# Twenty-four more dummy transpositions on TensorE, ahead of two layer norms of a transformer stack on eight cores

## The chip, the cores and the metric

The kernel runs on one Trainium2 chip, on all 8 cores, which are two dies of four (cores 0 to 3 and 4 to 7). Each core works on its own four of the 32 sequences, with no traffic between cores, so all cores run the same program on different data. The time is that of the device in microseconds (us) for the slowest core. TensorE's clock has two levels here, 1.2 and 2.4 GHz; the profile gives the granted clock of a stretch as a share of the higher one.

## The reference, cut to what matters

Activations `x` have the shape (32, 64, 256), the context too. Everything is fp32.

```python
# layer 0: narrow heads (16 heads of 16)
ln_out = layernorm(hidden_states, ln1_s, ln1_b)          # norm 1
q, k, v = split(ln_out @ w_qkv + b_qkv, 3)
x = hidden_states + ctx(q, k, v, ltor_mask) @ w_ao + b_ao
ln_out = layernorm(x, ln2_s, ln2_b)                      # norm 2
x = x + ctx(ln_out @ w_q + b_q, *split(encoder_states @ w_kv + b_kv, 2), cross_mask) @ w_co + b_co
x = x + gelu(layernorm(x, ln3_s, ln3_b) @ w1 + b1) @ w2 + b2   # norm 3
# layer 1: wide heads (16 heads of 128), twice against the same context
h = _layer_norm(x, ln1_scale, ln1_offset)                # norm 4
x = x + _cross_attention(h, xf_1, wq1, bq1, wk1, bk1, wv1, bv1, wo1, bo1, bias_k1, bias_v1)
h = _layer_norm(x, ln2_scale, ln2_offset)                # norm 5
x = x + _cross_attention(h, xf_2, wq2, bq2, wk2, bk2, wv2, bv2, wo2, bo2, bias_k2, bias_v2)
h = _layer_norm(x, ln_mlp_scale, ln_mlp_offset)          # norm 6
return x + gelu(h @ w_fc1 + b_fc1, approximate=False) @ w_fc2 + b_fc2
```

A wide cross attention projects h to q (256 to 16 heads of 128) and the context to k and v, adds one learned key and value, takes the softmax over 65 keys, and projects the heads back to 256.

## The kernel before, in words

Each core has 256 tokens (4 sequences of 64). Tiles have 128 partitions: tokens in two tiles (t = 0, 1), the 256 channels in two parts (p = 0, 1). Weights come in 44 units of 512 KB. SyncE loads each into `stage`; ScalarE rounds it to its high half `ring_hi` (L511), and GpSimd subtracts to get the low half `ring_lo` (L467, a few on VectorE, L641). A product of fp32 accuracy is then three products of halves (hi·hi, hi·lo, lo·hi), made by `three_halves` (L254), so a 256 by 256 projection of one pair of heads is 12 matmuls of 128x256. Results go to one of three PSUM banks called `fill`. A step K, V or Q of a pair of heads fills such a bank ("a fill" below); K and Q are evacuated by ScalarE (L567), V by VectorE (L741). Scores go to `S`, the transposed probabilities to `PT`, the context to `C`, and the output projection sums in `acc`.

The order of all work is one hand-made list, `STEPS`. Every engine walks through it and does its own share of each step, with semaphores between engines; an engine never leaves its own order. `layer_steps` gives the base list; a table `FILLS_BEFORE` puts the K and V fills, which need only the context, ahead of named steps; `SPLITS_BEFORE` places the splits of weight units; `WARM_BEFORE` places dummy work.

A norm is four steps, numbered from 0, so the fourth norm has n = 3. In ("add", n-1) VectorE adds `acc` to x (L780) and makes the moments (L610, L614, L618); in ("stats", n) GpSimd takes the power -1/2 (L477); in ("z", n) VectorE makes z = (x - mean) · rstd, one instruction for each token tile t (L648); in ("turn", n) TensorE transposes z in four 128x128 transpositions (L868), two for t = 0 and two for t = 1, each pair as soon as its z is there. Then ScalarE and VectorE apply scale and offset and split the result in two halves `hT_hi` and `hT_lo` (L522, L527, L659, L664), which the Q fills read.

At the fourth norm the list reads: add 2, stats 3, K 9, V 9, z 3, V 10, two splits, turn 3, K 10, Q 0, Q 1, S 0, S 1. At the fifth: out 7, add 3, stats 4, three splits, z 4, K 13, V 13, one split, turn 4, K 14, Q 8, Q 9, S 8. So from the end of each turn three fills, 36 matmuls, lead to the first scores.

A step ("warm", st, count) on TensorE is `count` transpositions of the identity `ident` into `PT` (L859). They read only constants, nobody reads their result, and they wait for nothing. Before the change there are four: 13 ahead of the first turn, 8 ahead of K0, 23 ahead of the sixth turn, and 9 ahead of the first step of the last MLP: 53 transpositions.

Of the kernel before, what the change touches and what calls it, by code (L numbers as in the profile page):

```python
# [55 lines left out]
SELF, CROSS = 1, 2  # L56
# [62 lines left out]
def placed(steps, items, before):  # L119
# [46 lines left out]
}  # L166

WARM_BEFORE = {
    ("turn", 0): 13, ("K0", SELF): 8, ("turn", 5): 23, ("up", 1, 0): 9,
}  # L170

SHIFTED_BY_DVE = {
# [943 lines left out]
```

## Time and profile before

| | us |
|---|---|
| median of three runs | 234.1 (233.99 to 234.94) |
| the profiled execution | 233.11 |
| its span, slowest core (cores 1 and 6) | 231.2 |
| its span, fastest core (core 0) | 226.9 |
| TensorE busy, core 6 | 203.9 (88%), 1709 matmuls |
| VectorE, ScalarE, GpSimd busy, core 6 | 144.0, 137.1, 112.3 |
| all DMA traffic, core 6 | 27.70 MB, mean 120 GB/s |

The profile is one execution, seen core by core; where no core is named it is core 6, one of the two slowest. A span runs from the first to the last instruction of a core. A busy share says how full an engine is on average, not what a stage waits for; that is read from the idle time before an instruction and from the chain of work that ended last. The duration of a matmul is modelled and contains its latency, so starts per microsecond say more on its pace than durations do.

### The profile page before, as it was taken

To read this page: it belongs to the slowest core of one execution; us is meant where nothing else is said; L and a number is where in the kernel's file an instruction comes from. 1 tells how busy PE (TensorE), PEld (TensorE's weight loads), DVE (VectorE), ACT (ScalarE), POOL (GpSimd) and SP (SyncE) were. 2 spreads that over 40 slices of the span, in tenths; PEclk is the share of its full clock that TensorE was granted. 3 is DMA by queue.
4 is the path that set the end of the run, shared out by engine and by line. 5 is a ranking of instruction groups with operands and counts; after the bars stand their busy time and mean duration, and the time that the engine had idled before them with its cause. 6 is when DMAs were issued, how large, how long until landed. Compare 5 with 4: busy or idle time off the path is not lost.

```text
span 231.2 us, 4357 instructions; the slowest of 8 cores (226.9 to 231.2 us)
## 1 busy us (share of the span) xinstructions
PE 203.9 (88%) x1709; PEld 192.4 (83%) x1709; DVE 144.0 (62%) x312; ACT 137.1 (59%) x274; POOL 112.3 (49%) x65
## 2 busy tenths in 40 slices
PE   0776967998998989996999999995999999989994
PEld 0775867998978989995899999994999998878893
DVE  3186945556889666898257565538266667645572
ACT  2356277544676738942669787694436978642730
POOL 3257466923440675599005553478920258046600
PEclk9979996799999999998899999999799999999999
DMA  3994996200862272978402335214750241000001
GB/s 103 209 319 110 210 359 215 92 3 0 229 227 91 94 186 86 240 214 222 146 3 63 121 95 181 84 44 147 191 174 10 84 112 72 1 3 0 1 3 45
DMA packets 8437, 27.70 MB, mean 120 GB/s; under 512 B 928, under 2 KB 2144, under 8 KB 8416
## 3 DMA queue, kind: packets, MB, share of 16 engines
q1 hardware_dynamic: 8368, 27.39, 40.4%
q8 instruction: 14, 0.23, 0.5%
q14 instruction: 7, 0.06, 0.1%
q10 hardware_dynamic: 48, 0.02, 0.0%
HBM read 27.13 MB, written 0.28 MB: 119 GB/s over the span
## 4 chain that ended last, share of the span: by engine, by line
PE 56%; DVE 13%; ACT 10%; DMA 9%; POOL 6%; issue 3%; SPq 1%; DVEq 0%; ACTq 0%
PE fill L254 28%; PE acc L254 11%; DMA stage<-in_w_units 8%; PE C L987 5%; ACT ring_hi L511 4%; POOL ring_lo L467 4%; PE S L966 3%; DVE z L648 3%; DVE probs L758 2%; PE C L920 2%; PE fill L928 2%; POOL rstd L477 2%; PE PT L976 2%; DVE x_sb L780 2%; ACT scores L551 1%
## 5 line engine op out<-in xcount | busy, mean ns | idle before, releaser
L467 POOL TENSOR_TENSOR ring_lo<-stage,ring_hi 128x1024 fp32r<-128x1024 f32 x39 | 94.5, 2437 | 91.5 <-ACT ring_hi L511 91.5
L511 ACT ACTIVATE ring_hi<-stage 128x1024 fp32r<-128x1024 f32 x44 | 45.7, 1058 | 11.7 <-DMA stage<-in_w_units 11.6
L254 PE MATMUL fill<-hT_hi,ring_hi 128*128 128x256 f32 x108 | 33.9, 317 | 3.1 <-POOL ring_lo L467 2.5
L254 PE MATMUL fill<-hT_hi,ring_lo 128*128 128x256 f32 x108 | 32.0, 299 | 0.0
L254 PE MATMUL fill<-hT_lo,ring_hi 128*128 128x256 f32 x108 | 29.4, 296 | 0.1
L254 PEld LDWEIGHTS fill<-hT_hi,ring_hi 128*128 128x128 f32 x108 | 22.4, 208 | 4.7 <-POOL ring_lo L467 2.7
L567 ACT ACTIVATE kT<-fill,bk_rel 128x256 f32<-128x256 f32 x32 | 13.4, 472 | 20.4 <-PE fill L254 20.4
L765 DVE SCALAR_TENSOR_TENSOR ctxT_lo<-C,small_sb,ctxT_hi 128x256 fp32r<-128x256 f32 x32 | 14.0, 479 | 17.2 <-ACT ctxT_hi L587 17.1
L254 PEld LDWEIGHTS fill<-hT_hi,ring_lo 128*128 128x128 f32 x108 | 22.5, 209 | 0.0
L254 PE MATMUL fill<-c_hi,ring_hi 128*128 128x256 f32 x68 | 20.5, 301 | 1.8 <-issue 1.5
L254 PEld LDWEIGHTS fill<-hT_lo,ring_hi 128*128 128x128 f32 x108 | 21.0, 206 | 0.5 <-DVE hT_lo L664 0.3
L254 PE MATMUL fill<-ring_hi,c_hi 128*128 128x256 f32 x68 | 21.0, 308 | 0.0
L254 PE MATMUL acc<-ring_hi,ctxT_hi 128*128 128x256 f32 x72 | 20.0, 300 | 0.0
L254 PE MATMUL fill<-ring_hi,c_lo 128*128 128x256 f32 x68 | 19.8, 291 | 0.0
L254 PE MATMUL fill<-ring_lo,c_hi 128*128 128x256 f32 x68 | 19.8, 290 | 0.0
L254 PE MATMUL fill<-c_hi,ring_lo 128*128 128x256 f32 x68 | 19.7, 290 | 0.0
L254 PE MATMUL fill<-c_lo,ring_hi 128*128 128x256 f32 x68 | 19.7, 290 | 0.0
L254 PE MATMUL acc<-ring_lo,ctxT_hi 128*128 128x256 f32 x72 | 18.8, 282 | 0.0
L987 PE MATMUL C<-blocks,v 128*128 128x128 f32 x128 | 17.2, 277 | 1.2 <-ACT blocks L581 1.1
L567 ACT ACTIVATE q<-fill,small_sb 128x256 f32<-128x256 f32 x32 | 13.4, 471 | 6.9 <-PE fill L254 6.7
L987 PEld LDWEIGHTS C<-blocks,v 128*128 128x128 f32 x128 | 15.6, 191 | 1.8 <-ACT blocks L581 1.8
L581 ACT ACTIVATE blocks<-PT 64x256 f32<-64x256 f32 x32 | 12.1, 377 | 6.9 <-PE PT L976 6.6
(97 smaller groups left out, 497.4 us busy)
## 6 DMA issues: line engine op xcount, KB each, us to landing
stage<-in_w_units SPq DMA_DIRECT2D x44, 512.0 KB, 5.3
bv_rel<-bv_scratch SPq DMA_DIRECT2D x4, 512.0 KB, 7.0
rows_sb<-in_rows SPq DMA_DIRECT2D x1, 896.0 KB, 11.3
x_sb<-in_x SPq DMA_DIRECT2D x1, 256.0 KB, 3.0
heads<-in_cT SPq DMA_DIRECT2D x1, 256.0 KB, 11.5
out<-x_sb SPq DMA_DIRECT2D x2, 128.0 KB, 1.8
small_sb<-in_small SPq DMA_DIRECT2D x1, 188.0 KB, 3.9
masks<-in_masks SPq DMA_DIRECT2D x1, 160.0 KB, 11.1
```

The source lines that it names most:

```text
L254: done = pe.matmul(out, weights(a, part), moving(b, part), start=(first and n == 0), stop=(last and n == len(products) - 1))
L467: pool.tensor_tensor(lo[:, :], raw(key[0])[:, :], hi[:, :].bitcast(F32), ALU.subtract).then_inc(unit_lo[False].sem, 1)
L477: pool.tensor_tensor(rstd[:, t:t + 1], rstd[:, t:t + 1], power[:, t:t + 1], ALU.pow).then_inc(rstd_done.sem, 1)
L511: act.activation(unit(u)[0][:, :], raw(u)[:, :], ACT.Copy).then_inc(unit_hi.sem, 1)
L567: last = act.activation(dst[:, odd, :], filled(st)[:, odd * T:(odd + 1) * T], ACT.Identity, bias=bias)
L581: last = act.activation(blocks[g % 2][part, :, :, part].rearrange("p e t q -> p t e q"), pt[part, :, :, :], ACT.Copy)
L648: dve.tensor_scalar(z[:, t, :], x[:, t, :], mv[:, t, 0:1], rstd[:, t:t + 1], ALU.subtract, ALU.mult)\
L758: dve.tensor_tensor(by_seq(probs[i][:, :]), e[i][:, :, 0:SEQ], total[i][:, :].unsqueeze(2).to_broadcast([P, B, SEQ]), ALU.mult).then_inc(p ...
L765: dve.scalar_tensor_tensor(ctxT[g % CTX_SLOTS][1][:, odd, :], C[:, odd * T:(odd + 1) * T], col("xv1", 2 * g + odd), ctxT[g % CTX_SLOTS][0] ...
L780: dve.tensor_tensor(x[:, t, :], acc[:, t * D:(t + 1) * D], x[:, t, :], ALU.add).then_inc(x_added.sem, 1)
L966: last = pe.matmul(by_key(st)[odd * SEQ:(odd + 1) * SEQ, b, 0:SEQ], q[g % Q_SLOTS][:, odd, tok], kT[g % KV_SLOTS][:, odd, tok], start=True ...
L987: last = pe.matmul(C[:, first:first + P], v[g % KV_SLOTS][:, t, odd * HD1:(odd + 1) * HD1], blocks[g % 2][:, odd, t, :], start=True, stop= ...
```

## The change

`WARM_BEFORE` gets two more entries: 12 transpositions of the identity for ("turn", 3) and 12 for ("turn", 4), the turns of the fourth and the fifth norm.

```diff
 WARM_BEFORE = {
-    ("turn", 0): 13, ("K0", SELF): 8, ("turn", 5): 23, ("up", 1, 0): 9,
+    ("turn", 0): 13, ("K0", SELF): 8, ("turn", 3): 12, ("turn", 4): 12, ("turn", 5): 23, ("up", 1, 0): 9,
 }
```

`schedule` puts a warm step straight ahead of its turn, and then the K and V fills of `FILLS_BEFORE` between the two. So where the dummies really stand is seen in TensorE's order. At the fourth norm they stand behind V 9 and ahead of V 10 (the rows "fill<-ring_..., c_..." are a V fill, context as weights):

```order
 L254 MATMUL fill<-ring_lo,c_hi 128x256
 L254 MATMUL fill<-ring_hi,c_lo 128x256
+L859 MATMUL PT<-small_sb 128x128 x12
 L254 MATMUL fill<-ring_hi,c_hi 128x256
 L254 MATMUL fill<-ring_lo,c_hi 128x256
```

Nothing is taken out; V 10's 12 matmuls and the turn's transpositions follow the dummies. At the fifth norm the dummies stand behind the last output product of the layer (out 7, into `acc`) and ahead of K 13 and V 13:

```order
 L254 MATMUL acc<-ring_lo,ctxT_hi 128x256
 L254 MATMUL acc<-ring_hi,ctxT_lo 128x256 x2
+L859 MATMUL PT<-small_sb 128x128 x12
 L254 MATMUL fill<-c_hi,ring_hi 128x256
 L254 MATMUL fill<-c_lo,ring_hi 128x256
```

Here two fills, 24 matmuls, lie between the dummies and the turn. The orders of VectorE, ScalarE, GpSimd and SyncE are unchanged.

## Rows read from the trace of the kernel before

**Rows 1.** Page: head, and clock in 40 slices (tenths of full speed)
```profile
span 231.2 us, 4357 instructions; the slowest of 8 cores (226.9 to 231.2 us)
...
PEclk9979996799999999998899999999799999999999
```

**Rows 2.** The cores: span and mean granted TensorE clock
```profile
core 3: 229.9 us, clock 0.962
...
core 6: 231.2 us, clock 0.963
core 7: 229.1 us, clock 0.968
```

**Rows 3.** Chain that ended last, core 6: start us, us, what
```profile
106.65 0.61 DVE v L741
...
107.31 6.09 PE fill L254 x36
...
161.84 6.06 PE fill L254 x36
...
216.47 4.30 PE fill L254 x32
```

**Rows 4.** Stretch of core 6: busy (count) of five engines, PEclk, DMA, GB/s
```profile
109.00:110.00 1.00, 1.00 (x7) 1.00 (x7) 0.09 (x1) 0.41 (x2) 1.00 (x1) 0.50 0.82 311
```

**Rows 5.** Stretches of core 6, fifth norm
```profile
164.00:165.00 1.00, 1.00 (x7) 1.00 (x6) 0.00 (x0) 0.84 (x2) 1.00 (x1) 0.50 0.53 53
```

**Rows 6.** Timeline, core 6, TensorE: start us, us, what [idle before it <-releaser]
```profile
106.71 0.44 PE L868 MATMUL fill<-small_sb,z 128*128 128x128 f32 x2 [2.03 <-DVE z L648]
...
113.31 0.69 PE L966 MATMUL S<-kT,q 128*64 128x64 f32 x16
...
161.25 0.44 PE L868 MATMUL fill<-small_sb,z 128*128 128x128 f32 x2 [2.37 <-DVE z L648]
...
167.84 0.69 PE L966 MATMUL S<-kT,q 128*64 128x64 f32 x16
```

**Rows 7.** Timeline of core 7, TensorE
```profile
106.18 0.44 PE L868 MATMUL fill<-small_sb,z 128*128 128x128 f32 x2 [2.03 <-DVE z L648]
...
111.35 0.69 PE L966 MATMUL S<-kT,q 128*64 128x64 f32 x16
...
159.27 0.44 PE L868 MATMUL fill<-small_sb,z 128*128 128x128 f32 x2 [2.37 <-DVE z L648]
```

**Rows 8.** Stretch 104 to 112, core 6 and then core 7
```profile
104.00:112.00 8.00, 5.81 (x34) 5.30 (x33) 4.94 (x7) 2.11 (x6) 6.13 (x4) 0.79 0.85 224
...
104.00:112.00 8.00, 5.81 (x56) 5.17 (x54) 4.52 (x6) 3.17 (x8) 5.63 (x3) 1.00 0.93 250
```

**Rows 9.** Timeline of core 3, TensorE
```profile
106.82 0.44 PE L868 MATMUL fill<-small_sb,z 128*128 128x128 f32 x2 [2.03 <-DVE z L648]
...
111.99 0.69 PE L966 MATMUL S<-kT,q 128*64 128x64 f32 x16
```

**Rows 10.** Stretch 158 to 168, core 7 (last of eight such rows)
```profile
158.00:168.00 10.00, 8.56 (x67) 8.13 (x68) 4.57 (x9) 3.89 (x9) 9.36 (x5) 0.83 0.54 161
```

**Rows 11.** Timeline of core 6, TensorE, sixth norm
```profile
210.62 2.67 PE L859 MATMUL PT<-small_sb 128*128 128x128 f32 x23
213.59 0.41 PE L868 MATMUL fill<-small_sb,z 128*128 128x128 f32 x2 [0.31 <-DVE z L648]
```

**Rows 12.** Timeline of core 6, GpSimd and VectorE, fifth norm
```profile
158.71 9.39 POOL L467 TENSOR_TENSOR ring_lo<-stage,ring_hi 128x1024 fp32r<-128x1024 f32 x4
158.77 2.42 DVE L648 TENSOR_SCALAR z<-x_sb,mv,rstd 128x256 f32<-128x256 f32 x1 [0.45 <-POOL rstd L477]
```

**Rows 13.** Z on VectorE, the whole span: ns min/median/max, first and last start
```profile
L648 DVE TENSOR_SCALAR z<-x_sb,mv,rstd x12: 411/414/2428, 5.3 to 213.9; 128x256 f32<-128x256 f32 x12
```

**Rows 14.** Timeline of core 6, ScalarE, fifth norm
```profile
161.62 0.56 ACT L522 ACTIVATE hT_hi<-fill,small_sb 128x256 fp32r<-128x256 f32 x1 [2.65 <-PE fill L868]
```

**Rows 15.** Stretches of core 6, sixth norm
```profile
214.00:215.00 1.00, 0.64 (x7) 0.64 (x7) 0.47 (x2) 0.27 (x1) 0.61 (x1) 1.00 0.00 0
```

## The prediction

> **What bounds the kernel now.** I read the page first, then the core list, the chain that ended last, and the two turns themselves microsecond by microsecond. Its head gives spans from 226.9 to 231.2 us, and its clock line shows a few slices below full; the change lies by two of them [rows 1]. All eight cores do the same amount of work, yet the slowest decides the time: core 6 has 231.2 us, cores 3 and 7 have 229.9 and 229.1 [rows 2].
>
> The chain [rows 3] is the same at the fourth and at the fifth norm. The output sums end, VectorE makes the moments, GpSimd the reciprocal root, VectorE z; from 107.31 and from 161.84 on the chain is 36 fill matmuls of TensorE, one after the other. They take 6.09 and 6.06 us, 0.169 us each. At the sixth norm 32 such fills take 4.30 us, 0.134 us each, although these too wait for the halves of hT. So the fills behind the fourth and the fifth turn are slow, and they are on the path.
>
> Why they are slow stands in the microsecond stretches. From 109 to 110 TensorE is fully busy with 7 matmuls at a granted clock of 0.50 (1.2 GHz), and the same holds from 164 to 165 [rows 4, 5]. Ahead of both it had stood idle for the second half of z: 2.03 us at the fourth turn and 2.37 us at the fifth [rows 6]. The low clock comes after the idle stretch, when the real work has begun.
>
> **What a low clock costs here.** One term of the sum can be read without a model, since two cores escaped. From the second pair of turn transpositions to the first score matmul, core 6 needs 113.31 - 106.71 = 6.60 us at the fourth norm, with the low clock [rows 6]. Core 7 had the same 2.03 us of idle time but kept the clock at 1.00 over the stretch from 104 to 112, where core 6 reads 0.79 [rows 7, 8]; it needs 111.35 - 106.18 = 5.17 us. Core 3 needs 111.99 - 106.82 = 5.17 us too [rows 9]. So one spell of low clock costs **1.43 us**. At the fifth norm core 6 needs 167.84 - 161.25 = 6.59 us [rows 6] for the same 36 fills, so the same 1.43 us is lost there. No core escaped at this norm: the eight rows of the stretch from 158 to 168 all read 0.83, and the last of them stands for them [rows 10].
>
> **What the change adds.** It adds 24 transpositions of the identity into PT, 12 for each turn, nothing else; VectorE, ScalarE, GpSimd and the queues keep their order. Their price is from the sixth norm, where 23 of them take 2.67 us [rows 11], 0.116 us each; 12 cost 12 x 0.116 = **1.39 us** of TensorE. They don't stand in the gap itself: one fill (12 matmuls) is behind them at the fourth norm and two at the fifth, so these fills and the first pair of transpositions come 1.39 us later, and the wait for z gets shorter by as much: 2.03 - 1.39 = 0.64 us is left at the fourth, 2.37 - 1.39 = 0.98 us at the fifth.
>
> What hides them is that wait, and it does not depend on TensorE. The second z takes 2.42 us, where the middle one of the twelve takes 0.41 [rows 12, 13]: it starts at 158.77, just behind a split subtraction of GpSimd that began at 158.71 [rows 12], and ends with it. All that leads there (the sum in acc, the moments, the root) stands ahead of the dummies or doesn't wait for them. So the price on the path is nothing as long as more than 1.39 us of idle time is left; without this cover it would be up to 2 x 1.39 = 2.78 us.
>
> Who waits for the delayed fills? VectorE takes the V fill only behind z, at 106.65 in the chain [rows 3]; TensorE had computed it before the wait of 2.03 us began, so 1.39 us later is still in time, and the fifth norm is alike. ScalarE takes the K fill at the fifth norm 1.39 us later, then a split, then hT; it stood idle for 2.65 us before hT [rows 14], so this stays hidden. The next fill after the turn waits for the bank of the V fill, which VectorE frees behind z as before. Each of these I cost at nothing.
>
> **What the change removes.** If TensorE has work in the stretch that is now idle, the clock should not fall behind it. The nearest row is the sixth norm, which already has 23 dummies: the wait for the first z there is 0.31 us, and the granted clock at 214 to 215 is 1.00 [rows 11, 15]. Between that case and the current one lies what is left after the change, 0.64 and 0.98 us. Cores 3 and 7 kept the full clock with even the whole 2.03 us, so even the present idle time passes without a fall on some cores, and 1.39 us less should do so on all. Bounds for each norm are therefore nothing gained (the clock falls all the same) and 1.43 us gained; I take 1.43 us twice, because it lies nearest to the rows with a short wait.
>
> A rule of the Trainium skill speaks against this. "TensorE: Matmul & The Clock Gate", section "Part 4: PE-mode transpose", says that transpositions don't count as activity in the way matmuls do, and that the full clock doesn't engage for them. By that rule both spells stay. The row of the sixth norm disagrees: its turn has little but 23 transpositions ahead of it, and the clock stays at 1.00 [rows 11, 15]. But the trace has no sixth norm without them.
>
> What is late next, once the spells are gone? Behind the fills the scores wait for ScalarE's evacuation of q. On core 7, which had no spell at the fourth norm, the whole 1.43 us stayed won up to the fifth: the fifth turn's second pair of transpositions comes 159.27 - 106.18 = 53.09 us after the fourth's there, and 161.25 - 106.71 = 54.54 us after it on core 6, 1.45 us more [rows 6, 7]. I read from this that no other engine and no transfer takes the gain back on the way.
>
> **The sum.** By core, taking from each span 1.43 us for each spell it had at these norms: core 6 goes to 231.2 - 2.86 = 228.3 us; core 3, with one spell, to 229.9 - 1.43 = 228.5; core 7 to 229.1 - 1.43 = 227.7 [rows 2]. The slowest core is then at 228.5, 2.7 us less than now. In another execution the slowest core is more likely one that had both spells, so I take 2.8 us. The profiled execution took 233.11 us, 1.9 us over its span and 1.0 us below the median of 234.1. Against its own time this gives 233.1 - 2.8 = 230.3 us; against the median, which is what is compared, 234.1 - 2.8 = **231.3 us**, 1.2% faster. What the change leaves alone moves single executions too: the three timed and the profiled one lie between 233.11 and 234.94.
>
> **The rivals.**
> - One norm only. The fifth has 0.98 us of wait left and two fills between the dummies and the gap; there, or on the slowest core alone, the clock may still fall. For it: all eight cores fell there, and the price of failure on one core is the whole gain of that norm, since the slowest sets the time. Against it: 0.98 us is under half of what cores 3 and 7 outlived. Time: 234.1 - 1.43 = 232.7 us.
> - The dummies don't hold the clock: they run, the idle time becomes shorter, and both spells stay. The rule above says this. The low clock would still come after the wait, so nothing on the path changes: 234.1 us.
> - Slower: the cover is gone. The mechanism is the second z. If GpSimd's subtraction starts after z has begun, z takes 0.41 us [rows 13], the second pair could go 2.0 us earlier, and the dummies stand in its way. It decides from the point at which less than 1.39 us of idle time is left. Cost: up to 2.78 us if the clock falls anyway, 236.9 us at the worst, and 235.5 us for one norm. Against it: the wait is 2.03 us on cores 3, 6 and 7 alike [rows 6, 7, 9], and what sets it, the order on GpSimd, is not touched.
>
> **How the numbers follow.** I give the forecast 0.83, one norm only 0.07, no effect 0.06, slower 0.04. The range reaches from 230.2 (both spells gone in an execution with few early ones) to 232.9, which takes in the case of one norm; what lies above it has 0.10. About 0.5%, 1.2 us, is what a measurement of this kernel can tell from no change. Faster by more than that are the forecast and nearly all of the one-norm case, 0.88; within it 0.08; slower 0.04.
>
> **What would show it.** In the profile after, the granted clock at the fourth and fifth turn should read 1.00 on all cores, with no microsecond of 7 matmuls behind the turn; the chain's two stretches of 36 fills should take 4.6 us each, not 6.1; the wait for z should read about 0.6 and 1.0 us, and the group of dummies 77 in place of 53. The second z should still take 2.4 us. Wrong would be: a clock of 0.50 after either turn (the second rival), no wait for z at all (the third), or a new wait of TensorE between the two norms that takes back what the fills won.

## The result, and the profile after

| | median us (runs) | kernel before beside it | ratio, 95% interval |
|---|---|---|---|
| first comparison | 230.46 (4) | 234.05 (4) | 0.9856 [0.981, 0.9903] |
| repeated, beside the second group of runs | 230.44 (12) | 232.17 (17) | 0.9902 [0.9865, 0.994] |

The change makes the kernel about 1% to 1.4% faster; 231.3 us (1.2%) was forecast. Single executions fall into a fast and a slow state; the medians are over all of them and the ratios over the fast ones, so a ratio is not quite the quotient of its medians (they differ by up to 0.0024). The profiled execution took 230.05 us, with a span of 228.3 us on its slowest core, which is core 1 here. The page of the kernel after, head and clock line (against [rows 1]):

```profile
span 228.3 us, 4405 instructions; the slowest of 8 cores (223.0 to 228.3 us)
...
PEclk9977997999999999999999999999999999999999
```

The digits 8, 8 and 7 behind the two turns (slices 19, 20 and 29 of 40) are gone; what is left below 9 stands in the first fifth of the span. The chain that ended last, core 1 (against [rows 3]):

```profile
104.15 2.46 DVE z L648
...
107.27 4.66 PE fill L254 x36
...
157.29 2.45 DVE z L648
...
160.40 4.63 PE fill L254 x36
```

The 36 fills behind each turn take 4.66 and 4.63 us where they took 6.09 and 6.06: 1.43 us less each. The second z takes as long as before. The timeline of core 1, TensorE (against [rows 6]):

```profile
102.74 1.47 PE L859 MATMUL PT<-small_sb 128*128 128x128 f32 x12
...
105.48 0.38 PE L868 MATMUL fill<-small_sb,z 128*128 128x128 f32 x2
106.67 0.44 PE L868 MATMUL fill<-small_sb,z 128*128 128x128 f32 x2 [0.81 <-DVE z L648]
...
111.84 0.69 PE L966 MATMUL S<-kT,q 128*64 128x64 f32 x16
```

```profile
154.01 1.47 PE L859 MATMUL PT<-small_sb 128*128 128x128 f32 x12
...
159.80 0.44 PE L868 MATMUL fill<-small_sb,z 128*128 128x128 f32 x2 [1.23 <-DVE z L648]
...
164.96 0.69 PE L966 MATMUL S<-kT,q 128*64 128x64 f32 x16
```

From the second pair of transpositions to the first scores it is 111.84 - 106.67 = 5.17 us and 164.96 - 159.80 = 5.16 us, which is what cores 3 and 7 had at the fourth norm before [rows 7, 9]. The waits for z went from 2.03 to 0.81 us and from 2.37 to 1.23 us. A stretch of core 1 (columns as in [rows 4, 5]) shows the pace at a granted clock of 1.00, and 163 to 164 reads the same. The counts, 10 in place of 7, take in matmuls that merely reach into the stretch; by their starts it is one matmul each 0.12 us in place of 0.21:

```profile
109.00:110.00 1.00, 1.00 (x10) 1.00 (x10) 0.05 (x1) 0.83 (x2) 1.00 (x1) 1.00 0.64 156
```

It holds on every core. The stretches 102 to 116 and 158 to 172 read 1.00 on all eight; the last core of each list is shown (against [rows 8, 10]):

```profile
102.00:116.00 14.00, 12.71 (x125) 11.89 (x123) 9.01 (x16) 7.75 (x16) 6.45 (x4) 1.00 0.56 152
```

```profile
158.00:172.00 14.00, 13.64 (x138) 12.53 (x139) 8.19 (x20) 7.46 (x17) 8.29 (x4) 1.00 0.48 151
```

### The profile page after: what moved, and what is told of

Its sections match the earlier page's. It is cut to its first block, busy times and chain, and to the rows that moved or that the text cites. A ratio compares the mean times of both kernels' runs of the same rounds, so it can differ in the third digit from the quotient of the medians.

```text
span 228.3 us, 4405 instructions; the slowest of 8 cores (223.0 to 228.3 us)
## 1 busy us (share of the span) xinstructions
PE 204.1 (89%) x1733; PEld 191.9 (84%) x1733; DVE 144.0 (63%) x312; ACT 136.6 (60%) x274; POOL 112.3 (49%) x65
## 4 chain that ended last, share of the span: by engine, by line
PE 56%; DVE 12%; DMA 11%; ACT 10%; POOL 6%; issue 3%; SPq 1%; DVEq 0%; ACTq 0%
PE fill L254 28%; PE acc L254 12%; DMA heads<-in_cT 6%; PE C L987 5%; DMA stage<-in_w_units 4%; ACT ring_hi L511 4%; POOL ring_lo L467 4%; PE S L966 3%; DVE z L648 3%; DVE probs L758 2%; PE fill L928 2%; POOL rstd L477 2%; PE PT L976 2%; DVE x_sb L780 2%; PE S L898 2%
## 5 line engine op out<-in xcount | busy, mean ns | idle before, releaser
L254 PE MATMUL fill<-hT_hi,ring_hi 128*128 128x256 f32 x108 | 32.6, 306 | 2.1 <-POOL ring_lo L467 1.6
L254 PE MATMUL fill<-hT_hi,ring_lo 128*128 128x256 f32 x108 | 30.6, 288 | 0.0
L765 DVE SCALAR_TENSOR_TENSOR ctxT_lo<-C,small_sb,ctxT_hi 128x256 fp32r<-128x256 f32 x32 | 14.0, 478 | 17.1 <-ACT ctxT_hi L587 17.0
L254 PEld LDWEIGHTS fill<-hT_hi,ring_hi 128*128 128x128 f32 x108 | 21.2, 197 | 3.5 <-POOL ring_lo L467 1.9
L254 PEld LDWEIGHTS fill<-hT_hi,ring_lo 128*128 128x128 f32 x108 | 21.3, 197 | 0.0
L254 PEld LDWEIGHTS fill<-hT_lo,ring_hi 128*128 128x128 f32 x108 | 20.3, 197 | 1.0 <-DVE hT_lo L664 0.7
L254 PE MATMUL fill<-ring_hi,c_hi 128*128 128x256 f32 x68 | 20.5, 301 | 0.0
L254 PE MATMUL fill<-ring_hi,c_lo 128*128 128x256 f32 x68 | 19.2, 283 | 0.0
L254 PE MATMUL fill<-ring_lo,c_hi 128*128 128x256 f32 x68 | 19.2, 282 | 0.0
```

The source lines that it names most:

```text
L254: done = pe.matmul(out, weights(a, part), moving(b, part), start=(first and n == 0), stop=(last and n == len(products) - 1))
L765: dve.scalar_tensor_tensor(ctxT[g % CTX_SLOTS][1][:, odd, :], C[:, odd * T:(odd + 1) * T], col("xv1", 2 * g + odd), ctxT[g % CTX_SLOTS][0] ...
```

## The yardstick for the experiments

The time of a kernel is that of its slowest core, and the part ahead of the second turn, some 50 us, differs by several microseconds from core to core and from execution to execution. In the changed kernel the spans run from 223.0 to 228.3 us, although all cores need the same from the second turn on. So I read each experiment in two ways: by the ratio to the kernel before, and by two pieces of each core's timeline, from the fourth turn's second pair of transpositions to the fifth's ("four to five"), and from there to the end of the span ("five to end"). Before, core 6 has 161.25 - 106.71 = 54.5 us and 231.2 - 161.25 = 69.9 us [rows 2, 6]. After, core 1 has 159.80 - 106.67 = 53.13 us and 228.3 - 159.80 = 68.5 us. Each piece is 1.4 us shorter. "Four to five" holds the clock behind the fourth turn and the wait at the fifth; "five to end" holds the clock behind the fifth turn. Where the fourth turn itself moves, a third piece shows it, from the start of the third turn's transpositions to the fourth's second pair ("three to four"): 106.71 - 85.78 = 20.93 us before (core 6) and 106.67 - 85.72 = 20.95 us after (core 1).

My theory: idle time of TensorE ahead of a turn lets its clock fall behind it; the idle time is there because GpSimd's subtraction holds up the second z; dummies help by filling idle time, and cost nothing while idle time is left. The rivals: one norm brings all; transpositions don't count; the gain is of another kind. The first four runs shared one chip, the next four another, the last four a third.

## Experiments

The first four edits are against the changed kernel and show only the part of the line of `WARM_BEFORE` that differs. What the others are against is said with each.

**Dummies at the fourth norm only.**

```diff
-    ("turn", 3): 12, ("turn", 4): 12, ("turn", 5): 23,
+    ("turn", 3): 12, ("turn", 5): 23,
```

> Dummies at the fourth norm only. Theory (idle time ahead of the turn lets the clock fall, dummies hold it, each norm by itself): granted clock 1.00 behind the fourth turn on every core, 0.50 for a spell behind the fifth; from the fourth turn's second pair of transpositions to the fifth's 53.1 us as in the changed kernel, from there to the end 69.9 us as before; about 1.4 us less than before, 232.6 us. Rival (only one of the two norms brings the gain, the fourth one nothing): the time of before, 234.05 us, or all of the gain here, 230.5 us.

234.74 us beside 235.41, ratio 0.9953 [0.992, 0.9987]. Five to end is 69.7 to 69.9 us on six cores, as before, and 68.4 to 68.5 on cores 4 and 7, which escaped. Four to five is 53.1 to 53.8 us on seven cores; the longer ones are cores 6 and 7, which read 0.81 from 98 until 110 us, so the clock was not at 1.00 behind the turn on every core. Core 3 missed my expectation most: 54.5 us. Its stretches, its turn, and its z:

```profile
98.00:104.00 6.00, 5.75 (x42) 5.29 (x41) 5.31 (x10) 2.73 (x4) 6.00 (x5) 0.81 0.78 256
...
108.00:110.00 2.00, 2.00 (x11) 2.00 (x11) 0.00 (x0) 0.84 (x2) 0.00 (x0) 0.50 0.60 238
```

```profile
99.95 1.75 PE L859 MATMUL PT<-small_sb 128*128 128x128 f32 x12
...
103.35 0.46 PE L868 MATMUL fill<-small_sb,z 128*128 128x128 f32 x2
105.61 0.44 PE L868 MATMUL fill<-small_sb,z 128*128 128x128 f32 x2 [1.80 <-DVE z L648]
```

```profile
100.77 4.78 DVE L648 TENSOR_SCALAR z<-x_sb,mv,rstd 128x256 f32<-128x256 f32 x2
```

The last matmuls of the first MLP ran here at a granted clock of 0.81, a reading that neither first profile had. And both z were held up here, not the second alone: the two take 4.78 us, where one takes 0.41 when nothing is in its way. The same is seen on cores 1, 2 and 6, and three to four is 105.61 - 82.32 = 23.29 us on core 3, 2.3 more than on the cores without it: more than a spell of low clock costs. The dummies covered the wait for the first z, and 1.80 to 1.85 us of wait for the second was left on these four cores. Behind it core 3 fell to 0.50, while cores 1 and 2 read 1.00. So dummies help by the idle time that they leave, and this depends on when z comes. That the fourth norm alone brings nothing or all is excluded: by the interval of the ratio, if narrowly, and by the pieces, in which seven of eight cores had no spell of 0.50 behind the fourth turn.

**Dummies at the fifth norm only.**

```diff
-    ("turn", 3): 12, ("turn", 4): 12, ("turn", 5): 23,
+    ("turn", 4): 12, ("turn", 5): 23,
```

> Dummies at the fifth norm only. Theory: 53.1 us (cores that escape) or 54.5 us between the two turns as before, 68.5 us from the fifth turn to the end on every core; about 1.4 us less than before, 232.6 us; the gains of this run and of the one with the fourth norm alone add up to that of the changed kernel. Rival (one norm brings all): 234.05 or 230.5 us.

234.49 us, ratio 0.9956 [0.9925, 0.9987]. Five to end is 68.45 to 68.48 us on all eight cores, as expected. Four to five is worse than expected, 53.8 to 55.4 us, because this chip adds the reading of 0.81 ahead of the fourth turn, on six cores a late first z (a wait of 1.4 to 1.7 us for it, and then 1.8 for the second), and on most cores 0.50 behind it for longer. Core 1, stretches:

```profile
92.00:104.00 12.00, 11.06 (x84) 10.84 (x83) 9.98 (x16) 6.96 (x10) 11.31 (x6) 0.83 0.65 208
104.00:110.00 6.00, 3.72 (x16) 3.20 (x17) 5.00 (x7) 0.95 (x2) 3.77 (x3) 0.60 0.83 274
158.00:172.00 14.00, 12.61 (x122) 11.69 (x121) 9.17 (x18) 6.43 (x14) 11.82 (x7) 1.00 0.66 182
```

The two gains fit together: 0.47% and 0.44% make 0.91%, and the repeated run of the whole change gave 0.98%. With intervals of 0.3% and more on each, that agrees with a sum and doesn't prove one. Each gain, 1.1 us, is under the 1.43 us of a single core; a likely reason is that the spread of the early part decides which core is the slowest, and that can be one that had no spell to lose.

**Four dummies in place of twelve.**

```diff
-    ("turn", 3): 12, ("turn", 4): 12, ("turn", 5): 23,
+    ("turn", 3): 4, ("turn", 4): 4, ("turn", 5): 23,
```

> 4 dummies at each of the two norms in place of 12; that shortens the waits of 2.03 and 2.37 us by some 0.45 us each, to 1.6 and 1.9 us. Theory: the clock is kept where the idle time is short enough; with 1.6 us left more cores escape at the fourth norm than the two of before, at the fifth with 1.9 us a few; a time between 231 and 234 us. Rival (what counts is that some work stands there, not how much): clock 1.00 on all cores at both norms and 230.5 us.

234.96 us, ratio 0.9983 [0.9958, 1.0008]: no gain that can be told from none. At the fifth norm the cores split. Five kept the clock (68.4 to 68.6 us from five to end), three lost it (69.7 to 69.9). Cores 3 and 5, the same stretch, with the clock third from the right:

```profile
158.00:172.00 14.00, 11.77 (x115) 10.84 (x114) 9.18 (x18) 6.43 (x14) 11.73 (x7) 1.00 0.57 188
```

```profile
158.00:172.00 14.00, 11.77 (x104) 10.85 (x104) 8.03 (x14) 5.51 (x13) 10.96 (x6) 0.88 0.53 176
```

```profile
160.87 0.45 PE L868 MATMUL fill<-small_sb,z 128*128 128x128 f32 x2 [2.08 <-DVE z L648]
```

The last row is core 5's wait at that turn, 2.08 us. Without dummies at the fifth norm, where the wait is 2.37 us, none of eight cores kept the clock in the first profile of before, one in the second (below), and two in the run with the fourth norm only; with about 2.1 us here five of eight did; with 1.23 us all. At the fourth norm the two cores without the reading of 0.81 had 1.66 us left and kept the clock, and so did core 0 with 1.08 us; the five whose first z was late too had 1.8 us left for the second and fell. It is the amount that counts, not that some work stands there: the rival falls.

**Twenty-four in place of twelve.**

```diff
-    ("turn", 3): 12, ("turn", 4): 12, ("turn", 5): 23,
+    ("turn", 3): 24, ("turn", 4): 24, ("turn", 5): 23,
```

> 24 dummies at each of the two norms. They take 24 x 0.116 = 2.8 us (by the starts in the changed kernel rather 2.6), more than the waits of 2.03 and 2.37 us that hide them. Theory of the cover: no wait for the second z is left, the clock stays 1.00, and what sticks out costs 0.3 to 0.8 us at each norm: 0.9 to 1.2 us more than with 12, 231.5 us. Rival (dummies cost nothing at all, the queue runs over them): 230.5 us.

232.06 us beside 235.41, ratio 0.988 [0.985, 0.9911]. Core 6, which had no reading of 0.81, timeline of TensorE at the fourth norm:

```profile
97.21 2.78 PE L859 MATMUL PT<-small_sb 128*128 128x128 f32 x24
...
101.27 0.60 PE L868 MATMUL fill<-small_sb,z 128*128 128x128 f32 x4
```

The four transpositions are one group without a wait: the cover is used up, as expected. What sticks out at the fourth norm shows in three to four, 101.48 - 80.18 = 21.30 us there against 20.95, so 0.35 us, as expected. Four to five is 53.24 us, 0.1 more than with 12, so at the fifth norm it is 0.1 us where I expected 0.3 to 0.8; the dummies are cheaper than I priced them (below), and that wait was the longer one. This ratio lies between the two of the change itself, so the times don't tell 24 from 12.

**The changed kernel again, and the kernel before with a profile on the same chip.** No edit.

> The changed kernel once more, beside the others on one chip. If the gains of the two norms add up (0.9953 and 0.9956 for one norm alone), the ratio is 0.991; if the first comparison (0.9856) stands, each norm alone should have given more than it did. Theory: ratio between 0.986 and 0.991; fifth turn to end 68.5 us on all cores, fourth turn to fifth 53.1 us wherever the clock stays at 1.00.

> The kernel before with a profile on this chip. The runs with dummies at one norm showed a granted clock of 0.81 in the first MLP (93 to 104 us) on six cores or more, which the first profiles did not. If that belongs to the chip and not to the dummies, it is here too, with 0.50 behind the fourth and the fifth turn on most cores, and 69.9 us from the fifth turn to the end.

After: 230.44 us, ratio 0.9902 [0.9865, 0.994], inside the range that I gave and next to the 0.991 of two gains that add up; four to five 53.12 to 53.15 us on all cores, five to end 68.4 to 68.9. Before: 232.04 us; four to five 54.5 us on seven cores and 53.1 on one, five to end 69.9 us on seven and 68.5 on one. So one core of eight escaped at each norm. The reading of 0.81 is missing on this chip: all eight cores read 1.00 from 92 to 102 us. On the chip that had it no profile of the kernel before was made, so whether it would have been there too stays open.

**GpSimd waits for both z, no dummies.** This takes the supposed cause of the idle time away. The edit is against the changed kernel.

```diff
 WARM_BEFORE = {
-    ("turn", 0): 13, ("K0", SELF): 8, ("turn", 3): 12, ("turn", 4): 12, ("turn", 5): 23, ("up", 1, 0): 9,
+    ("turn", 0): 13, ("K0", SELF): 8, ("turn", 5): 23, ("up", 1, 0): 9,
 }
+AFTER_Z = {("qo", 2): 3, ("qo", 9): 4}
...
                 if kind == "split" and key[0] not in LO_BY_DVE:
                     hi, lo = unit(key[0])
+                    if key[0] in AFTER_Z:
+                        pool.wait_ge(z_done.sem, z_done.after(("z", AFTER_Z[key[0]], NT - 1)))
```

> The kernel before, no new dummies; GpSimd waits for both z of the fourth and of the fifth norm before its first split there. Theory of the cover (the second z is held up by GpSimd's subtraction, that is the idle time, and the idle time lets the clock fall): z takes 0.41 us, the waits of 2.03 and 2.37 us go down to under 0.5 us, the clock stays at 1.00 with no dummy: 2.0 + 1.4 us less at each norm, 6.8 us in all, 228.6 us beside 235.4. Rival (z is slow for another reason): z still 2.4 us, 235.4 us.

227.5 us beside 232.17, ratio 0.9775 [0.9735, 0.9815]; repeated on the chip of the last group 0.9751 [0.9678, 0.9824]. All z of core 0 (ns min, median, max; L652 is the former L648), and its timeline of TensorE around the two turns (L872 is the former L868):

```profile
L652 DVE TENSOR_SCALAR z<-x_sb,mv,rstd x12: 411/412/418, 5.5 to 208.5; 128x256 f32<-128x256 f32 x12
```

```profile
104.66 0.87 PE L872 MATMUL fill<-small_sb,z 128*128 128x128 f32 x4
105.68 0.39 PE L256 MATMUL fill<-c_hi,ring_hi 128*128 128x256 f32 x1 [0.16 <-DVE v L745]
...
110.25 0.69 PE L970 MATMUL S<-kT,q 128*64 128x64 f32 x16
```

```profile
156.17 0.44 PE L872 MATMUL fill<-small_sb,z 128*128 128x128 f32 x2 [0.36 <-DVE z L652]
```

No z is longer than 0.418 us, the long waits are gone, and with no dummy at either turn the clock stays up:

```profile
100.00:116.00 16.00, 15.51 (x146) 14.64 (x146) 10.88 (x26) 9.88 (x19) 10.58 (x7) 1.00 0.53 183
152.00:172.00 20.00, 18.55 (x177) 16.88 (x177) 13.02 (x31) 11.48 (x24) 13.64 (x8) 1.00 0.50 159
```

Three to four is 105.09 - 86.17 = 18.92 us on core 0, 2.0 less than before, and four to five is 51.1 us on all cores, 3.4 less, as my theory has it (1.43 for the clock, 2.0 for z). Five to end is 69.55 us, only 0.3 less than before in place of 1.4: something gave 1.1 us back. Core 0, VectorE and then GpSimd:

```profile
164.12 1.79 DVE L762 TENSOR_TENSOR probs<-e,total 128x256 f32<-128x256 f32 x1
```

```profile
156.19 9.43 POOL L471 TENSOR_TENSOR ring_lo<-stage,ring_hi 128x1024 fp32r<-128x1024 f32 x4 [0.53 <-DVE z L652]
```

The four subtractions now end at 165.6, and the probabilities of the first pair of heads, which usually take 0.43 us, start under the last of them and take 1.79. That accounts for 1.1 us: the three pieces gain 2.0 + 3.4 + 0.3 = 5.7 us where I expected 6.8. The median gained 4.7 us; the missing 1.0 us lies ahead of these pieces, or in which core is the slowest, and stays open.

**The same wait with the dummies.** Against the run before it.

```diff
-    ("turn", 0): 13, ("K0", SELF): 8, ("turn", 5): 23, ("up", 1, 0): 9,
+    ("turn", 0): 13, ("K0", SELF): 8, ("turn", 3): 12, ("turn", 4): 12, ("turn", 5): 23, ("up", 1, 0): 9,
```

> The changed kernel with the same wait on GpSimd. Theory: the cover of the dummies is gone, so they cost their own time: 12 x 0.11 = 1.3 us at each norm more than the run without them, 2.6 us in all, about 231.2 us; clock 1.00. Rival (dummies are free anywhere): the time of the run without them.

227.79 us, ratio 0.9828 [0.9769, 0.9887], beside 0.9775 without the dummies: the intervals overlap, and the 2.6 us that I expected are not there. The pieces, alike on all eight cores, are sharper. Three to four is 105.54 - 85.56 = 19.98 us on core 0, 1.06 more than without dummies; four to five is 51.8 us, 0.7 more; five to end 68.9, 0.65 less. So here, where no wait hides them, the dummies cost 1.06 and 0.7 us at the two turns, and 1.15 us in all: not the 2.6 us of my theory, and not nothing as the rival has it. The dummies do delay the turn (the same row as above without them starts at 105.68 with a wait of 0.16; here the four transpositions stand right behind the last fill, and the fill behind them waits 0.35 us for VectorE):

```profile
105.33 0.60 PE L872 MATMUL fill<-small_sb,z 128*128 128x128 f32 x4
106.27 0.39 PE L256 MATMUL fill<-c_hi,ring_hi 128*128 128x256 f32 x1 [0.35 <-DVE v L745]
```

But a later turn at the fifth norm also makes the probabilities start later under GpSimd's last subtraction. They take 1.11 us here and 1.79 without dummies, and these 0.7 us are what comes back:

```profile
165.36 1.11 DVE L762 TENSOR_TENSOR probs<-e,total 128x256 f32<-128x256 f32 x1
```

**Without the 23 dummies of the sixth norm.** The kernel before, less its own dummies there.

```diff
-    ("turn", 0): 13, ("K0", SELF): 8, ("turn", 5): 23, ("up", 1, 0): 9,
+    ("turn", 0): 13, ("K0", SELF): 8, ("up", 1, 0): 9,
```

> The kernel before without its 23 dummies ahead of the sixth turn. My prediction used that turn as the row nearest to the change, without a trace in which the dummies are missing. Theory (idle time ahead of a turn lets the clock fall, transpositions hold it): TensorE idle for about 2.9 us ahead of the sixth turn's first pair, granted clock 0.50 for a spell behind it on most cores, 1.4 us more on those: 233.5 us beside 232.2. Rival (transpositions don't count as activity): no difference, 232.2 us, clock 1.00 there.

234.22 us beside 232.95, ratio 1.0057 [1.0019, 1.0095]. Core 4, the sixth turn's first pair and a stretch behind it (against [rows 11, 15]):

```profile
212.89 0.41 PE L868 MATMUL fill<-small_sb,z 128*128 128x128 f32 x2 [2.81 <-DVE z L648]
```

```profile
214.00:216.00 2.00, 2.00 (x12) 2.00 (x10) 1.58 (x4) 1.59 (x3) 0.95 (x1) 0.50 0.00 0
```

The wait is 2.81 us and the clock reads 0.50 behind it. From 200 to 220 us all eight cores read 0.83 or 0.91, where all eight read 1.00 before. So the 23 transpositions held the clock there. This run is also the one that tells two things apart: at the fourth and the fifth norm the dummies push a row of real matmuls closer to the turn, and those alone might have held the clock; ahead of the sixth turn nothing but the dummies stands. It is thus the direct answer to the rule of the Trainium skill that I had set against the change ("TensorE: Matmul & The Clock Gate", section "Part 4: PE-mode transpose"): in this kernel transpositions do count.

**GpSimd's fourth split also waits for the probabilities.** Against the run in which GpSimd waits for both z, without dummies.

```diff
+AFTER_PROBS = {("qo", 11): 8}
...
+                    if key[0] in AFTER_PROBS:
+                        pool.wait_ge(probs_done.sem, probs_done.after(("N", AFTER_PROBS[key[0]])))
```

> As the run in which GpSimd waits for z and no dummy is added; the fourth of its splits at the fifth norm also waits for the probabilities of the first pair of heads. In the run before those probabilities took 1.79 us in place of 0.42 beside that split, and TensorE waited 0.88 us for them. Theory (any two-operand instruction of VectorE in the on-chip memory is held up by such a subtraction, not z alone): 0.43 us for them, no wait, fifth turn to end 68.5 us in place of 69.55; about 1 us less, 226.5 beside 227.5. Rival (the delay comes from somewhere else): no difference.

226.52 us, ratio 0.9725 [0.9669, 0.9781]. Five to end is 68.5 to 68.8 us on all cores, 1.0 less than without it. The probabilities on core 4 (L765 is the former L758):

```profile
163.80 0.43 DVE L765 TENSOR_TENSOR probs<-e,total 128x256 f32<-128x256 f32 x1
```

0.43 us, as expected. In time the run can't be told from its neighbour (0.9751 [0.9678, 0.9824]); the pieces show the gain.

**Dummies in the first attention too.** Against the run before it. The dummies write into `PT`, so those ahead of a transposition of probabilities also wait until the one before has been taken from there.

```diff
-    ("turn", 0): 13, ("K0", SELF): 8, ("turn", 5): 23, ("up", 1, 0): 9,
+    ("turn", 0): 13, ("K0", SELF): 8, ("S0", SELF, 0): 8, ("T0", SELF, 1): 4, ("T0", SELF, 2): 6, ("turn", 5): 23, ("up", 1, 0): 9,
...
+                    if key[0][0] == "T0":
+                        pe.wait_ge(T_taken.sem, T_taken.after(named("T0")[named("T0").index(key[0]) - 1]))
```

> The run with both waits of GpSimd, and dummies at three waits of the first attention: 8 ahead of the first scores, 4 and 6 ahead of the second and third transposition of probabilities, where the cores have spells of 0.50 between 18 and 43 us. Theory: fewer such spells, second turn up to 3 us earlier on the cores that had two or three, which are the slowest: 224.5 us. Rival (the waits there are too short and too many to be filled; the dummies stand in the way): same or up to 2 us more than without them.

225.01 us, ratio 0.9673 [0.9606, 0.974]: the fastest of the study. The interval overlaps with that of the run before it, so the step between them (226.52 to 225.01 us) is likely, not shown. Spans and mean clocks of two cores:

```profile
core 3: 218.9 us, clock 1.000
...
core 6: 222.2 us, clock 1.000
```

Cores 3 and 6 have no low clock at all. Yet core 6, at 1.000, is the slowest: the second turn's second pair comes at 47.8 us on core 3 and at 51.0 us on core 6, so what spreads the cores in the first 50 us is then not the clock alone. That was not followed further.

**The wait for z once more**, beside the three others.

> The run in which GpSimd waits for z, without new dummies, once more beside the three others on one chip: ratio to the kernel before 0.9775 as before, 0.973 to 0.982; second turn to third etc. as measured (18.5, 51.1 and 69.55 us from turn to turn and to the end), clock 1.00 from the third turn on.

227.5 us, ratio 0.9751 [0.9678, 0.9824], with 51.1 us from four to five on all cores, as expected.

## Why the prediction was right, and where not

- **What bounds the kernel.** Right. The fills behind the two turns were on the path, most of them at half pace; at full pace they take 4.66 and 4.63 us, where I had said 4.6. The count of 7 matmuls in a microsecond was misread as a pace (5 start in it); no term rests on it.
- **What a spell costs.** 1.43 us, read from the two cores that escaped, was measured as 6.60 - 5.17 = 1.43 and 6.59 - 5.16 = 1.43 us. Reading the price from cores of the same execution made this term need no model.
- **The clock holds on all cores at both norms.** Right in both profiles of the changed kernel. The rival of one norm only is out by these profiles, and by the two runs with one norm each; the rival that transpositions don't count by the run without the 23. My margin was smaller than it looked, though: on the chip with the reading of 0.81, where both z were late, one core fell in spite of 12 dummies, and with 4 dummies three of eight cores fell at the fifth norm.
- **The price of the dummies.** This term was mis-sized: 12 x 0.116 = 1.39 us. The waits shrank by 2.03 - 0.81 = 1.22 and 2.37 - 1.23 = 1.14 us, 0.10 us for each dummy. I had divided a group's duration by its count, and that duration includes the latency of the last. By the starts, the first dummy and the turn's first pair are 105.48 - 102.74 = 2.74 us apart, of which V 10's 12 matmuls take 1.44 us (12 x 0.12); 1.30 us are left for 12 dummies, 0.108 each. That the waits shrank by a little less still is in part the second z, which took 2.46 us in place of 2.43. The waits left are therefore longer (0.81 and 1.23 us against 0.64 and 0.98); it changed no sum, since the price was hidden, but it took away safety.
- **The cover.** Right: z of 2.4 us behind GpSimd's subtraction, shown by taking that away. But I used it as a cover for the dummies and did not follow it as a cost: it is the larger loss, 2.0 us at each turn beside the 1.43 us of a spell. The third rival was wrong by its sign, too. I had it slower than before by 1.4 to 2.8 us where the cover is gone; in the run where it is gone the dummies cost 1.06 and 0.7 us at the two turns and got 0.65 back, and the kernel with them is still 1.7% faster than before (0.9828), since what takes the cover away also brings each turn 2.0 us forward. In the change itself the cover stayed, so the rival's condition was never met.
- **What is late next.** Right for the change: both pieces are shorter by the whole 1.4 us. For the run without the collision at z it would have been wrong: there the probabilities ran into the same collision later and 1.1 us came back.
- **The sum.** 2.8 us were forecast; the measured medians differ by 3.6 us in the first comparison and by 1.7 us in the second. The pieces say 2 x 1.4 us for a core with both spells. The 0.8 us beyond that in the first comparison, with four executions of each kernel, are not of this mechanism: the way from the second turn to the fourth is as long in both kernels, so they come from the part ahead of the second turn or from chance, and that the forecast of the median came within 0.9 us is in part luck. The 1.1 us missing in the second are open in the same way.

## What to carry to other kernels

A low clock behind a wait is priced best by cores of the same execution that escaped it. Then ask what made the wait before filling it: here 24 dummies brought about 1%, and one wait of another engine at each turn, which let z go first, brought 2.2% to 2.5% with no dummies at all. A filler is right where the idle time can't be removed (ahead of the sixth turn, where removing it was not tried, 23 dummies are worth 0.6%), and it must leave little enough idle time in the worst execution, not in the profiled one.

## What the runs showed that I had not expected

- z and the probabilities on VectorE, started while a subtraction of GpSimd runs, end only when it has ended: z 2.4 us in place of 0.41, probabilities 1.79 in place of 0.43. With the order turned round no z takes over 0.418 us, and GpSimd's four subtractions take 9.43 us as before (9.39). The Trainium skill says this in "SBUF — State Buffer", section "Who interferes with whom": between GpSimd and an instruction of VectorE in a two-port mode, the one that issues first keeps the shared ports for its whole instruction and the other is blocked, and an operation of VectorE with both inputs in the on-chip memory contends with GpSimd's reads as well. The traces agree, with z for the first and the probabilities for the second. Two more such collisions stand on the chain of both kernels, and none of the runs removes them: after the change the probabilities of core 1 take 1.75 us at 181.69 and 2.36 us at 191.63, both while a subtraction of GpSimd runs, where 0.43 us is usual.
- A granted clock of 0.81 for some 10 us in the densest part of the kernel, the first MLP, on most cores of one chip, in four kernels, and in no profile of the other chips at that place. (In the run without the 23 dummies cores 6 and 7 read 0.81 in the last MLP, from 220 us on.) The Trainium skill, "TensorE: Matmul & The Clock Gate", section "Part 1: The HAM clock gate (the "warmup" mystery)", describes a limit of 13/16 on a die when three or more of its cores run dense matmuls; 13/16 is 0.8125. By that section of the Trainium skill such a limit takes in the whole die; here cores 4 and 5 read 1.00 from 98 to 104 us of their spans where cores 6 and 7 of the same die read 0.81, so the value agrees and the reach does not, as far as the profile can compare cores. That it is this limit was not tested.
- The same wait is passed by some cores and not by others: 2.03 us ahead of the fourth turn by two of eight in the first profile and by one of eight in the second. A single profile of one core would have shown either.
